# FFN routing rewritten: plain fp32 logits in four 32-column groups, one transpose for the scores and one for the combine weights, a block-diagonal select operand

## The chip, the cores and the metric

The kernel runs on one NeuronCore of one Trainium2 chip. The metric is the device time of one execution in microseconds. Below, PE is TensorE, DVE is VectorE, ACT is ScalarE, POOL is GpSimd and SP is SyncE.

## The reference: what is computed

Input x is 16 x 256 tokens of 128 features, 4096 tokens in all. The layer is FFN, then attention, then FFN again, and both FFNs use the same weights:

```
x = x + 0.5 * ffn(layernorm(x));  x = x + attention(layernorm(x));  x = x + 0.5 * ffn(layernorm(x))

ffn(x):                                          # per token, 16 experts, 4 groups of 4
    scores  = sigmoid(x @ gate_kernel)           # 128 -> 16
    choice  = scores + gate_bias
    best 2 of 4 groups by the sum of their two best, then the best 4 experts in them
    combine = 2.5 * chosen / sum(chosen)         # 16 weights per token, 12 of them zero
    y       = sum over experts e of combine[e] * (silu(x @ w_gate[e]) * (x @ w_up[e])) @ w_down[e]
    y      += (silu(x @ sw_gate) * (x @ sw_up)) @ sw_down      # shared part, width 128
```

Each expert is 64 wide. Attention is a linear attention with exponential random features, 16 heads of 8. The change does not touch it.

## The kernel before, in words

**Tiling.** The tokens are cut into 8 chunks of 512 (4 tiles of 128 tokens). A chunk goes through 9 blocks, j = 0 to 8: blocks 0 to 7 hold two experts each (128 hidden columns) and block 8 is the shared part. Weights and activations are held as a high and a low fp32r part, so each product is three passes (`three_passes`, L1261 to L1263: high x high, low x high, high x low) of 512 columns: gate into PSUM bank pG (L1261 to L1263, T0 for j = 8), up into pU (pC for j = 8), and, three blocks later, down into pY. The combine weights of a pair of experts are spread over its 128 hidden rows by one more product, pC = sel_r x combine_t (L1362).

**Element-wise work of a block.** ACT: silu_g from pG (L600), later gated_hi (`copy`, L538). DVE: weighted = pC * silu_g (L964), gated = pU * weighted (L1000). POOL: gated_lo (L437). Bank pC is single, so PE starts pC(j+1) only once weighted(j) has read it.

**Routing, spread between the blocks.** For the chunk after next (f+2): DVE statistics at j = 2, normalised xn at j = 3 (L795); PE transposes xn into bank T1 at j = 5 (L1269); ACT copies x_hi at j = 6 (`x_hi_part`); DVE forms x_lo after block 5 (L802); PE makes the logits at j = 6 (`logits`, three passes with the 16 gate columns padded to 128); ACT makes the sigmoid at j = 8 (`scores`, L551), with a table load ahead of it and another behind it for silu. For the next chunk: at j = 0 PE transposes the scores to token rows (`scores_to_tokens`, L1281), DVE runs 20 small routing steps during j = 0 to 7 and ends with combine_s (L940, L942), PE transposes it at j = 0 of that chunk (`transpose_combine`, L1287) and ACT copies it to combine_t (`combine_copy`, L538).

**Order.** Each engine's program is written out by hand; every engine runs its own list in order and waits on semaphores. In each FFN chunk 0 stands apart, chunks 1 to 5 are a hardware loop, chunks 6 and 7 stand apart. Only chunks 0 to 5 prepare a chunk f+2. Chunk 7 routes nothing. The first two chunks of each FFN have their logits ahead of it, in the banks of pG (FIRST_BANKS); those of the second FFN lie in the last rows of attention.

## Time and profile before

| | |
|---|---|
| three runs | 711.38, 712.95, 713.17 us; median 712.95 |
| profiled execution | span 710.5 us from first to last instruction; a time of its own beside the span is not given |
| busy share | PE 86%, DVE 84%, ACT 61%, POOL 57% |
| mean granted TensorE clock | 0.992 |
| FFN 1, attention, FFN 2 | about 0 to 230, 230 to 506, 506 to 710 us |

A row of a timeline gives start, length, engine, line, operation, output and inputs, count, and in brackets the idle time of the engine before it with what ended that. Matmuls overlap: a 512-column pass is listed with 0.39 us while the next starts 0.23 us later. A three-pass product of T, x_hi and gk is the logits.

### The profile page before, as it was taken

To read this page: it belongs to the slowest core of one execution; us is meant where nothing else is said; L and a number is where in the kernel's file an instruction comes from. 1 tells how busy PE (TensorE), PEld (TensorE's weight loads), DVE (VectorE), ACT (ScalarE), POOL (GpSimd) and SP (SyncE) were. 2 spreads that over 40 slices of the span, in tenths; PEclk is the share of its full clock that TensorE was granted. 3 is DMA by queue.
4 is the path that set the end of the run, shared out by engine and by line. 5 is a ranking of instruction groups with operands and counts; after the bars stand their busy time and mean duration, and the time that the engine had idled before them with its cause. 6 is when DMAs were issued, how large, how long until landed. Compare 5 with 4: busy or idle time off the path is not lost.

```text
span 710.5 us, 13025 instructions
## 1 busy us (share of the span) xinstructions
PE 609.3 (86%) x3264; PEld 487.2 (69%) x3264; DVE 597.9 (84%) x1572; ACT 431.1 (61%) x756; POOL 404.9 (57%) x426
## 2 busy tenths in 40 slices
PE   2689999999989778788888888877889999999997
PEld 1467777877867567676777677676667777777875
DVE  3898889889886689888999988988799889889873
ACT  4355664665655567677776676675455664665653
POOL 3455446545546566777677677776145545545554
PEclk9999999999999899999999999999999999999999
DMA  5200000000000000000000000000000000000000
GB/s 189 80 1 1 1 0 0 0 0 0 0 1 0 1 1 1 0 0 0 0 0 0 0 0 0 0 1 0 1 0 1 15 15 15 0 15 15 1 16 30
DMA packets 5882, 7.17 MB, mean 10 GB/s; under 512 B 856, under 2 KB 5344, under 8 KB 5856
## 3 DMA queue, kind: packets, MB, share of 16 engines
q1 hardware_dynamic: 5424, 5.10, 2.3%
q10 hardware_dynamic: 432, 1.77, 0.7%
q8 instruction: 11, 0.18, 0.1%
q14 instruction: 15, 0.12, 0.1%
HBM read 4.77 MB, written 2.10 MB: 10 GB/s over the span
## 4 chain that ended last, share of the span: by engine, by line
PE 38%; DVE 37%; issue 12%; POOL 7%; ACT 2%; DVEq 2%; DMA 1%; POOLq 0%; ACTq 0%
DVE x_hi L1112 5%; POOL gated_lo L437 5%; DVE xn L795 5%; DVE stack L1075 4%; PE pC L1362 3%; PE pG L1261 3%; PE pG L1263 2%; PE pG L1262 2%; PE pU L1263 2%; PE pU L1261 2%; PE pU L1262 2%; PE pY L1261 2%; PE pY L1263 2%; PE pY L1262 2%; DVE stats L782 2%
## 5 line engine op out<-in xcount | busy, mean ns | idle before, releaser
L437 POOL TENSOR_TENSOR gated_lo<-gated,gated_hi 128x512 fp32r<-128x512 f32 x144 | 185.1, 1290 | 194.8 <-ACT gated_hi L538 193.7
L600 ACT ACTIVATE silu_g<-pG 128x512 f32<-128x512 f32 x128 | 76.3, 596 | 88.2 <-PE pG L1263 85.1
L538 ACT ACTIVATE gated_hi<-gated 128x512 fp32r<-128x512 f32 x144 | 90.7, 630 | 58.7 <-DVE gated L1000 54.9
L964 DVE TENSOR_TENSOR weighted<-pC,silu_g 128x512 f32<-128x512 f32 x128 | 87.3, 682 | 34.4 <-PE pC L1362 16.1
L490 POOL TENSOR_TENSOR x_hi<-silu_g,x_lo 128x512 fp32r<-128x512 f32 x64 | 87.6, 1369 | 5.3
L1000 DVE TENSOR_TENSOR gated<-pU,weighted 128x512 f32<-128x512 f32 x128 | 87.4, 682 | 1.2
L1362 PE MATMUL pC<-combine_t,sel_r 128*128 (+1 forms) x128 | 52.8, 412 | 14.1 <-DVE weighted L964 12.7
L487 POOL TENSOR_SCALAR x_lo<-silu_g 128x512 fp32r<-128x512 f32 x64 | 44.7, 699 | 33.3 <-PE pC L1263 27.3
L1261 PE MATMUL pY<-gated_hi,w_hi 128*128 128x512 f32 x144 | 57.3, 398 | 1.6 <-POOL gated_lo L437 1.5
L1263 PE MATMUL pY<-gated_hi,w_lo 128*128 128x512 f32 x144 | 56.7, 394 | 0.0
L1262 PE MATMUL pY<-gated_lo,w_hi 128*128 128x512 f32 x144 | 56.6, 393 | 0.0
L1261 PE MATMUL pG<-x_hi,w_hi 128*128 (+1 forms) x128 | 54.9, 429 | 0.0
L795 DVE TENSOR_SCALAR xn<-X,meanvar,rstd 128x128 f32 (+1 forms) x96 | 51.4, 592 | 2.5 <-POOL rstd L395 2.5
L1261 PE MATMUL pU<-x_hi,w_hi 128*128 (+1 forms) x128 | 52.5, 410 | 0.3 <-DVE gated L1000 0.2
L1263 PE MATMUL pG<-x_hi,w_lo 128*128 (+1 forms) x128 | 51.4, 401 | 0.0
L1263 PE MATMUL pU<-x_hi,w_lo 128*128 (+1 forms) x128 | 51.1, 400 | 0.0
L1262 PE MATMUL pU<-x_lo,w_hi 128*128 (+1 forms) x128 | 51.0, 398 | 0.0
L1262 PE MATMUL pG<-x_lo,w_hi 128*128 (+1 forms) x128 | 50.9, 397 | 0.0
L1112 DVE TENSOR_TENSOR x_hi<-exp_k,x_lo 128x512 fp32r<-128x512 f32 x64 | 47.6, 785 | 3.6 <-ACT x_lo L538 3.6
L1436 PE MATMUL T<-ident,stack 128*104 128x128 f32 x256 | 35.1, 280 | 13.6 <-DVE stack L1102 12.4
L680 ACT ACTIVATE silu_g<-pG 128x512 f32<-128x512 f32 x64 | 36.9, 613 | 13.1 <-PE pG L1469 11.9
L1362 PEld LDWEIGHTS pC<-combine_t,sel_r 128*128 128x128 f32 x128 | 24.2, 189 | 27.5 <-DVE weighted L964 19.4
(190 smaller groups left out, 1668.2 us busy)
## 6 DMA issues: line engine op xcount, KB each, us to landing
X<-x_dram SPq DMA_DIRECT2D x8, 256.0 KB, 2.7
out_dram<-X SPq DMA_DIRECT2D x8, 256.0 KB, 2.1
exp_k<-wall_dram ACTq DMA_DIRECT2D x1, 576.0 KB, 4.9
silu_g<-wall_dram ACTq DMA_DIRECT2D x1, 576.0 KB, 6.1
gated<-wall_dram ACTq DMA_DIRECT2D x1, 576.0 KB, 9.2
kv_t<-pair_sel_dram SPq DMA_DIRECT2D x1, 512.0 KB, 8.9
wqkv_sb<-wqkv_dram SPq DMA_DIRECT2D x1, 192.0 KB, 2.7
rf_raw<-rft_dram SPq DMA_DIRECT2D x12, 2.0 KB
```

What stands on the lines that cost most here:

```text
L437: nc.gpsimd.tensor_tensor(gated_lo[:, j % 3], gated[:, j % 3], gated_hi[:, j % 3].bitcast(F32), ALU.subtract).then_inc(gated_lo_done, 1)
L490: nc.gpsimd.tensor_tensor(q_lo[:, cols], exp_q[:, cols], q_hi[:, cols].bitcast(F32), ALU.subtract).then_inc(q_lo_done, 1)
L538: return nc.scalar.activation(o, i, ACT.Copy)
L600: nc.scalar.activation(silu_g[:, j % 4], pG[:, j % 2], ACT.Silu).then_inc(silu_done, 1)
L795: last = nc.vector.tensor_scalar(xn[:, t * H:(t + 1) * H], X[:, ds(x0 + t * H, H)], meanvar[:, t, 0:1], rstd[:, t:t + 1], ALU.subtract, AL ...
L964: tt(weighted[:, j % 2], pC[:], silu_g[:, j % 4], ALU.mult).then_inc(s_used, 1)
L1000: tt(gated[:, j % 3], up, factor, ALU.mult).then_inc(gated_done, 1)
L1112: tt(k_lo[:, cols], exp_k[:, cols], k_hi[:, cols].bitcast(F32), ALU.subtract).then_inc(k_lo_done, 1)
L1261: nc.tensor.matmul(o, w_h, x_h, start=start, stop=False)
L1262: nc.tensor.matmul(o, w_h, x_l, start=False, stop=False)
L1263: return nc.tensor.matmul(o, w_l, x_h, start=False, stop=stop)
L1362: nc.tensor.matmul(pC[:], sel_r[:, j * P:(j + 1) * P], combine_t[:, cols], start=True, stop=True).then_inc(c_ready, 1)
```

## The change

- Logits: x is also copied in full fp32 to `xt_sb` (one more ACT copy in `x_hi_part`), and four plain fp32 matmuls of 128 columns, one for each tile of tokens, put 32 output rows each (16 used) at rows 32t of one [128, 128] block. gk_hi, gk_lo and the DVE subtraction are gone. In a chunk the logits stand at j = 7, not j = 6.
- Scores: sigmoid on 128 columns instead of 512, then one transpose instead of four.
- Combine weights: combine_s is [128, 4 x 32], one transpose instead of four; `combine_copy` then makes four copies of 32 rows x 128 columns into the diagonal blocks of combine_t, which is now one [128, 512] buffer zeroed once. sel_r holds its 32 rows four times, loaded by four DMAs.

```diff
+TS = 2 * EXPERTS
-GK_CONSTS = 6
+GK_CONSTS = 5
-        gk_hi = sb("gk_hi", [P, P], F32R)
-        gk_lo = sb("gk_lo", [P, P], F32R)
+        gk = sb("gk", [P, TS])
-        combine_t = sb("combine_t", [P, CHUNKS * CT], F32R)
+        combine_t = sb("combine_t", [P, CT], F32R)
+        xt_sb = sb("xt_sb", [P, CT])
-        scores_t = sb("scores_t", [P, CT])
+        scores_t = sb("scores_t", [P, P])
-        combine_s = sb("combine_s", [P, TILES, P], F32R)
+        combine_s = sb("combine_s", [P, TILES, TS], F32R)
-            sp.dma_start(sel_raw[:], pair_sel).then_inc(small_loaded, 16)
+            for t in range(TILES):
+                sp.dma_start(sel_raw[t * TS:(t + 1) * TS, :], pair_sel[0:TS, :]).then_inc(sel_loaded, 16)
-                steps.link(nc.gpsimd.memset(combine_s[:].bitcast(F32), 0.0))
+                steps.link(nc.gpsimd.memset(combine_t[:].bitcast(F32), 0.0))
...
             def x_hi_part(f, c, p, bank=T1[:]):
                 act.wait_ge(xt_ready, p + (1 + XT_CREDIT))
-                copy(x_hi[:, ds(c * CT, CT)], bank).then_inc(xhi_ready, 1)
+                if not isinstance(f, int) or f > 0:
+                    act.wait_ge(logits_ready, f)
+                copy(x_hi[:, ds(c * CT, CT)], bank)
+                copy(xt_sb[:], bank).then_inc(xhi_ready, 1)
...
-                nc.scalar.activation(scores_t[:], bank, ACT.Sigmoid).then_inc(scores_ready, 1)
+                nc.scalar.activation(scores_t[:], bank[:, 0:P], ACT.Sigmoid).then_inc(scores_ready, 1)
             def combine_copy(f, c):
                 act.wait_ge(combine_tok_t, f + 1)
-                copy(combine_t[:, ds(c * CT, CT)], T1[:]).then_inc(combine_t_ready, 1)
+                if isinstance(f, int) and f == 0:
+                    act.wait_ge(const_step, ROUTE_CONSTS)
+                for t in range(TILES):
+                    rows = slice(t * TS, (t + 1) * TS)
+                    last = copy(combine_t[rows, t * P:(t + 1) * P], T1[rows, 0:P])
+                last.then_inc(combine_t_ready, 1)
...
-            dve.wait_ge(small_hi_ready, 1)
-            tt(gk_lo[:, 0:EXPERTS], gk_raw[:], gk_hi[:, 0:EXPERTS].bitcast(F32), ALU.subtract).then_inc(small_lo_ready, 1)
...
             def logits(f, c, bank=T1[:]):
                 pe.wait_ge(xlo_ready, f + 1)
-                cols = ds(c * CT, CT)
-                three_passes(bank, gk_hi[:], gk_lo[:], x_hi[:, cols], x_lo[:, cols]).then_inc(logits_ready, 1)
+                for t in range(TILES):
+                    last = nc.tensor.matmul(bank[t * TS:(t + 1) * TS, 0:P], gk[:], xt_sb[:, t * P:(t + 1) * P],
+                                            start=True, stop=True, tile_position=(0, t * TS))
+                last.then_inc(logits_ready, 1)
 
             def scores_to_tokens(f, bank=T1[:]):
                 pe.wait_ge(scores_ready, f + 1)
-                for t in range(TILES):
-                    last = nc.tensor.transpose(bank[:, t * P:(t + 1) * P], scores_t[:, t * P:(t + 1) * P], ident[:])
-                last.then_inc(scores_tok_ready, 1)
+                nc.tensor.transpose(bank[:, 0:P], scores_t[:], ident[:]).then_inc(scores_tok_ready, 1)
 
             def transpose_combine(f):
                 pe.wait_ge(combine_ready, f + 1)
-                for t in range(TILES):
-                    last = nc.tensor.transpose(T1[:, t * P:(t + 1) * P], combine_s[:, t, :].bitcast(F32), ident[:])
-                last.then_inc(combine_tok_t, 1)
+                nc.tensor.transpose(T1[:, 0:P], combine_s[:].rearrange("p t s -> p (t s)").bitcast(F32),
+                                    ident[:]).then_inc(combine_tok_t, 1)
...
-                        if j == 6 and nxt2:
+                        if j == 7 and nxt2:
                             logits(f + 2, c + 2)
```

PE, the end of block 6 in the loop, before: the last pass of down, the logits, and the gate and first up pass of block 7. T is bank T1.

```order
198 L1263 MATMUL pY<-gated_hi,w_lo 128x512
199 L1261 ISA
200 L1261 MATMUL T<-x_hi,gk_hi 128x512
201 L1262 REGISTER_ALU
202 L1262 MATMUL T<-x_lo,gk_hi 128x512
203 L1263 MATMUL T<-x_hi,gk_lo 128x512
204 L1261 MATMUL pG<-x_hi,w_hi 128x512
205 L1262 MATMUL pG<-x_lo,w_hi 128x512
206 L1263 MATMUL pG<-x_hi,w_lo 128x512
207 L1343 REGISTER_ALU
208 L1261 MATMUL pU<-x_hi,w_hi 128x512
```

PE, the same place and on to the end of block 7, in the changed kernel (its line numbers are its own; T ahead of x_hi,w_hi is bank T0, block 8).

```order
191 L1272 MATMUL pY<-gated_hi,w_lo 128x512
192 L1270 MATMUL pG<-x_hi,w_hi 128x512
193 L1271 MATMUL pG<-x_lo,w_hi 128x512
194 L1272 MATMUL pG<-x_hi,w_lo 128x512
...
200 L1370 MATMUL pC<-combine_t,sel_r 128x512
201 L1270 MATMUL pY<-gated_hi,w_hi 128x512
202 L1271 MATMUL pY<-gated_lo,w_hi 128x512
203 L1272 MATMUL pY<-gated_hi,w_lo 128x512
204 L1285 MATMUL T<-xt_sb,gk 32x128 x4
205 L1270 MATMUL T<-x_hi,w_hi 128x512
```

The logits stand one whole block (gate, up, pC, down) later, ahead of block 8.

ACT, from gated_hi(6) to the end of the loop body, before.

```order
84 L538 ACTIVATE gated_hi<-gated 128x512 [waits down_done,gated_done]
85 L547 REGISTER_ALU
86 L551 ACT_TABLE_LOAD [waits scores_tok_ready]
87 L551 ACTIVATE scores_t<-T 128x512 [waits logits_ready]
88 L603 ACT_TABLE_LOAD [waits gated_done]
89 L603 ACTIVATE silu_s<-T 128x512 [waits g_ready]
90 L538 ISA [waits combine_tok_t]
91 L538 ACTIVATE combine_t<-T 128x512
92 L564 REGISTER_ALU
93 L538 ACTIVATE gated_hi<-gated 128x512 [waits down_done,gated_done]
```

The same place in the changed kernel.

```order
91 L539 ACTIVATE gated_hi<-gated 128x512 [waits down_done,gated_done]
92 L552 REGISTER_ALU
93 L556 ACT_TABLE_LOAD [waits scores_tok_ready]
94 L556 ACTIVATE scores_t<-T 128x128 [waits logits_ready]
95 L614 ACT_TABLE_LOAD [waits gated_done]
96 L614 ACTIVATE silu_s<-T 128x512 [waits g_ready]
97 L539 ACTIVATE combine_t<-T 32x128 [waits combine_tok_t]
98 L539 ACTIVATE combine_t<-T 32x128 x3
99 L575 REGISTER_ALU
100 L539 ACTIVATE gated_hi<-gated 128x512 [waits down_done,gated_done]
```

The sigmoid is a quarter as wide, one copy has become four, and in both programs the wait for the logits is on the sigmoid, behind the table load.

## Rows read from the trace of the kernel before

**Rows 1.** Page, busy time by engine, and the chain that ended last.

```profile
PE 609.3 (86%) x3264; PEld 487.2 (69%) x3264; DVE 597.9 (84%) x1572; ACT 431.1 (61%) x756; POOL 404.9 (57%) x426
...
PE 38%; DVE 37%; issue 12%; POOL 7%; ACT 2%; DVEq 2%; DMA 1%; POOLq 0%; ACTq 0%
```

**Rows 2.** Windows, one loop chunk: length, then busy us (instructions) by engine, clock, DMA.

```profile
103.90:129.20 25.30, 23.74 (x110) 18.68 (x109) 22.45 (x63) 15.44 (x25) 12.87 (x11) 1.00 0.00 0
```

**Rows 3.** Timeline of PE in that chunk.

```profile
103.85 0.60 PE L1287 MATMUL T<-ident,combine_s 128*128 128x128 f32 x4
104.20 0.47 PE L1261 MATMUL pU<-x_hi,w_hi 128*128 x1
...
118.64 0.50 PE L1362 MATMUL pC<-combine_t,sel_r 128*128 x1 [0.97 <-DVE weighted L964]
118.98 0.39 PE L1261 MATMUL pY<-gated_hi,w_hi 128*128 128x512 f32 x1
...
123.21 0.49 PE L1261 MATMUL T<-x_hi,gk_hi 128*128 x1 [0.58 <-DVE x_lo L802]
...
124.01 0.39 PE L1261 MATMUL pG<-x_hi,w_hi 128*128 x1
...
129.13 0.60 PE L1287 MATMUL T<-ident,combine_s 128*128 128x128 f32 x4
```

**Rows 4.** Timeline of ACT across the end of that chunk.

```profile
124.97 0.60 ACT L600 ACTIVATE silu_g<-pG 128x512 f32<-128x512 f32 x1 [2.14 <-PE pG L1263]
125.47 0.62 ACT L538 ACTIVATE gated_hi<-gated 128x512 fp32r<-128x512 f32 x1
126.11 1.28 ACT L551 ACT_TABLE_LOAD   x1
127.40 0.60 ACT L551 ACTIVATE scores_t<-T 128x512 f32<-128x512 f32 x1
128.02 1.28 ACT L603 ACT_TABLE_LOAD   x1
...
129.87 0.60 ACT L538 ACTIVATE combine_t<-T 128x512 f32 x1
130.36 0.62 ACT L538 ACTIVATE gated_hi<-gated 128x512 fp32r<-128x512 f32 x1
130.88 0.59 ACT L600 ACTIVATE silu_g<-pG 128x512 f32<-128x512 f32 x1
```

**Rows 5.** Timeline of DVE in that chunk and across its end.

```profile
108.99 1.06 DVE L830 TENSOR_TENSOR g_top<-pair_hi 128x16 f32<-128x16 f32 x1
...
122.41 0.66 DVE L802 TENSOR_TENSOR x_lo<-T,x_hi 128x512 f32 x1
...
123.59 0.68 DVE L964 TENSOR_TENSOR weighted<-pC,silu_g 128x512 f32<-128x512 f32 x1
...
124.63 0.69 DVE L1000 TENSOR_TENSOR gated<-pU,weighted 128x512 f32<-128x512 f32 x1
...
128.69 0.23 DVE L942 TENSOR_TENSOR combine_s<-combine,combine_s 128x64 fp32r<-128x64 f32 x1
...
131.69 0.69 DVE L964 TENSOR_TENSOR weighted<-pC,silu_g 128x512 f32<-128x512 f32 x1 [1.06 <-ACT silu_g L600]
```

**Rows 6.** Groups: line, engine, shapes, count, busy us, mean ns, idle.

```profile
L551 ACT ACTIVATE scores_t<-T 128x512 f32<-128x512 f32 x12 | 7.2, 598 | 0.1
...
L652 ACT ACTIVATE ln_n<-n,norm_least 128x64 f32<-128x64 f32 x16 | 6.2, 390 | 0.0
...
L538 ACT ACTIVATE gk_hi<-gk_raw 128x16 fp32r<-128x16 f32 x1 | 0.2, 215 | 2.1 <-DMA gk_raw<-gate_k_dram 2.1
...
L1429 PE MATMUL T<-wqkv_sb,x_t 128*128 128x384 f32 x64 | 28.0, 522 | 16.5 <-DVE qk_r L1106 16.1 <-ACT qk_r L538 0.3
```

**Rows 7.** Timeline, POOL in the same chunk; DVE in the last chunk.

```profile
108.73 1.29 POOL L437 TENSOR_TENSOR gated_lo<-gated,gated_hi 128x512 fp32r<-128x512 f32 x1 [0.42 <-ACT gated_hi L538]
...
683.71 0.69 DVE L964 TENSOR_TENSOR weighted<-pC,silu_g 128x512 f32<-128x512 f32 x1 [1.84 <-PE pC L1362]
```

More of the change, by code:

```diff
@@ L214, in macaron_kernel @@
         small_loaded = sem("small_loaded")
+        sel_loaded = sem("sel_loaded")
         rf_zeroed = sem("rf_zeroed")
@@ L404, in constants @@
                                                    fill=1.0, base=0, pattern=[[-1, P]], channel_multiplier=1))
-                steps.link(nc.gpsimd.memset(gk_hi[:].bitcast(F32), 0.0))
-                steps.link(nc.gpsimd.memset(gk_lo[:].bitcast(F32), 0.0))
+                steps.link(nc.gpsimd.memset(gk[:], 0.0))
                 assert steps.n == GK_CONSTS
@@ L516, in _ @@
             ffn(0, 0)
-            pool.wait_ge(small_loaded, 16 * 5)
+            pool.wait_ge(small_loaded, 16 * 4)
             attention(pool, row)
@@ L738, in _ @@
             act.wait_ge(const_step, GK_CONSTS)
-            copy(gk_hi[:, 0:EXPERTS], gk_raw[:]).then_inc(small_hi_ready, 1)
+            copy(gk[:, 0:EXPERTS], gk_raw[:]).then_inc(small_hi_ready, 1)
             x_hi_part(0, 0, 0, FIRST_BANKS[0])
@@ L818, in route_scores @@
                 tt(sfc[:].rearrange("p (t e) -> p t e", t=TILES),
-                   bank.rearrange("p (t e) -> p t e", t=TILES)[:, :, 0:EXPERTS],
+                   bank[:, 0:P].rearrange("p (t e) -> p t e", t=TILES)[:, :, 0:EXPERTS],
                    gb_rows[:].unsqueeze(1).broadcast_to((P, TILES, EXPERTS)), ALU.add).then_inc(sfc_ready, 1)
@@ L1361, in chunk @@
                             pe.wait_ge(s_used, m0 + (j + S_CREDIT))
-                            nc.tensor.matmul(pC[:], sel_r[:, j * P:(j + 1) * P], combine_t[:, cols], start=True,
+                            nc.tensor.matmul(pC[:], sel_r[:, j * P:(j + 1) * P], combine_t[:], start=True,
                                              stop=True).then_inc(c_ready, 1)
@@ L1602, in _ @@
             transpose_x(0, FIRST_BANKS[0], TILES)
-            pe.wait_ge(small_lo_ready, 1)
+            pe.wait_ge(small_hi_ready, 1)
             logits(0, 0, FIRST_BANKS[0])
```

7 lines of the change are left out of this document (3 added, 4 removed).

## The prediction

> **What bounds the kernel now.** I read the page first: PE 86% and DVE 84% busy, and a chain that ended last with 38% on PE and 37% on DVE [rows 1]. A mean over stages does not say which of two nearly full engines sets the pace, so next comes one loop chunk. It is 25.3 us long (the transpose of combine_s starts at 103.85 and again at 129.13, 25.28 later [rows 3]); PE is busy 23.74, DVE 22.45, ACT 15.44, POOL 12.87 [rows 2]. So PE idles 1.6 us and DVE 2.85. The reader is to see where. PE waits 0.97 for weighted ahead of pC at 118.64, and 0.58 for x_lo ahead of the logits at 123.21 [rows 3]: both times for DVE. DVE, in turn, waits 1.06 for silu_g of block 0 at 131.69 [rows 5], and ahead of that silu_g ACT has a stretch without a pause: gated_hi(6) at 125.47, table load, scores, table load, silu_s, combine_t, gated_hi(7), silu_g(0) at 130.88 [rows 4].
>
> That gives a ring which runs once a chunk and touches PE at one point only. From weighted(0) DVE works on with the routing steps between the blocks to gated(6) at 124.63 [rows 5]; gated_hi(6) follows on ACT, then the stretch of rows 4, then the next weighted(0). The point where PE enters is silu_g(7) at 124.97, which waited for pG(7) (started 124.01, behind the logits) and so holds gated_hi(6) to 125.47 [rows 3, 4].
>
> DVE's busy time in the ring has waits for POOL in it: g_top, 16 elements, took 1.06 us, from 108.99 to 110.05, while POOL's gated_lo ran from 108.73 to 110.02 [rows 5, 7]. These waits end when POOL ends, and POOL starts from gated_hi; PE's speed does not enter. The Trainium skill ("SBUF — State Buffer", section "SBUF: two separate sides") says that a DVE operation with two SBUF inputs and a GpSimd operation that reads SBUF lock each other out for a whole instruction. The trace agrees (110.05 against 110.02), and by that rule shorter PE work gives DVE none of this time back.
>
> **The change part by part, one loop chunk.**
>
> *PE.* Four transposes take 0.35 to the next start (103.85 to 104.20), and the pass behind them is listed with 0.47 instead of 0.39 [rows 3]: 0.43 for a group. One alone is 0.09 + 0.08, so each of two groups gives 0.26. The old logits take 123.21 to 124.01, 0.80, ahead of which the 0.58 wait goes. The new ones are plain fp32, each matmul in two records: 32 such matmuls of 384 columns show as x64 [rows 6]. At the spacing of a transpose of the same 128 columns, 0.09, which is the nearest row [rows 3], the eight records take 0.70 one after another, 0.8 with the restart behind them; if the four groups run side by side, 0.2; at a third of the 0.522 listed for 384 columns, and a restart on either side, 1.6. I take 0.8, so the matmuls themselves give nothing. The Trainium skill ("TensorEngine Tiling (Array Packing)", section "Tiling Modes") says that column tiles work independently, but also that changing the tiling mode drains the array, which speaks against a group placed between two full-width streams. No row shows either; by the first the logits would be near 0.2 us, by the second each switch adds about what the pass behind the transposes shows.
>
> PE therefore frees 0.58 + 2 x 0.26 = about 1.1 us a chunk. What is late next? With the logits gone from j = 6, pG(7) starts at 124.01 - 0.80 - 0.58 = 122.6, and pC(7), six passes of 0.23 later, would be due at 124.0. (A pass takes 0.34 to the next start behind a wait, 118.64 to 118.98, and the logits' other two (0.80 - 0.34) / 2 = 0.23 [rows 3].) But pC(7) needs weighted(6), which DVE runs from 123.59 to 124.27, behind x_lo (122.41) and the addition of y [rows 5]; so it starts at 124.3. From there to the transpose of combine_s come down in block 7, the logits, block 8's gate, up and down, and the next gate, 15 passes: 124.3 + 0.34 + 15 x 0.23 + 0.8 = 128.9. combine_s ends at 128.92 [rows 5]. So PE arrives when it may, and the 1.1 us are waits for DVE or not needed. ACT takes the transposed weights up behind silu_s, at about 129.4, so PE may be 0.2 late without harm.
>
> *ACT, the ring.* Three edits.
> - silu_g(7) no longer waits behind the logits, so gated_hi(6) starts right behind gated(6), which ends at 124.63 + 0.69 = 125.32 [rows 5]: 125.34 instead of 125.47, **-0.13**.
> - The sigmoid has 128 columns. A 16-column operation takes 0.215 [rows 6], a 512-column one 0.60 [rows 4]: 0.78 ns a column, so 0.30 for 128. The second table load does not overlap it (127.40 + 0.60, load at 128.02 [rows 4]), so the whole **-0.30** counts. The first load waits for nothing that moves, as its wait is for the transposed scores, and the logits, ready at about 124.3 + 0.34 + 0.7 + 0.8 = 126.1, come before it ends at 127.3.
> - combine_t in four copies of 128 columns. One of 512 took 0.49 to the next start (129.87 to 130.36), 0.11 less than its length [rows 4]. Four of 0.30 less 0.11 each make 0.76 to 0.80: **+0.29**. Bounds: four of 0.215 - 0.11, 0.42 (-0.07); four of 0.39, the dearest small row [rows 6], without overlap, 1.56 (+1.07). I take the line between the 16- and the 512-column row, as they are the same operation. The Trainium skill ("ScalarE: Activation LUTs", section "What ACT_TABLE_LOAD costs") gives 186 ns + 0.833 ns a column and an overlap of about 93 ns; its 0.20 a copy would make the term +0.31, and the trace's 0.60 and 0.11 agree.
>
> Sum of the ring: -0.13 - 0.30 + 0.29 = -0.14 a chunk, to -0.2 if the copies are a little cheaper. I use **-0.15**. There are 12 sigmoids from bank T1 [rows 6], one at each boundary where both table loads stand: 12 x 0.15 = **-1.8 us**.
>
> *The other edits of the loop.* The xt_sb copy adds 0.5 to ACT at j = 6. x_lo now waits for it, but x_lo's row at 122.41 has no idle time ahead of it [rows 5], DVE comes to it from its own work: nothing. Without that cover x_lo and weighted(6) would be up to 0.5 late. The single buffer combine_t adds no wait: the copy follows the transpose, which PE issues behind the last pC of the chunk before. The added wait for the previous logits on ACT is met a chunk earlier.
>
> *Chunks without routing.* In the last chunk of each FFN DVE waits for PE (1.84 ahead of weighted at 683.71 [rows 7]), so PE's shorter transpose counts: 2 x 0.26 = **-0.5**. In chunk 6 of each DVE is the pace, nothing.
>
> *The start of each FFN.* Here all is one chain. At the first, xt_sb adds 0.5 ahead of x_lo and of the weight copies behind it; the sigmoid gives 0.3, the transposes 0.26 each or twice that at the low clock, gk_lo's DVE operation and one memset lie beside waits, the four copies cost 0.3, and the logits are between 0.2 and 1.6 against 0.80, or the double of all three. At the second the routing on DVE covers most. I take **-0.3** each, between -1.2 and +1.0. The four DMAs of sel_r move the same bytes and their user is far behind; POOL and SP keep the rest of their order.
>
> Sum: -1.8 - 0.5 - 0.6 = -2.9 us, span 707.6. The execution profiled has a span of 710.5, the median of the runs is 712.95; what lies around the span (2.4 us by the median) does not change, so I set the sum against the median: 712.95 - 2.9 = **710.0 us**.
>
> **The rivals.**
> - *PE is the pace after all, and its gain counts in every chunk.* For it: PE is the fullest engine and heads the chain [rows 1]; DVE has 2.85 us to give [rows 2]. Against it: both waits of PE are for DVE. Price: 12 x 1.1 + 1.1 = 14.3 with the logits at 0.8, so 698.7; part of it gives 703 to 707.
> - *The four copies cost more than they save, on the ring.* Place: ACT between silu_s and gated_hi(7). It turns at 0.92 us for the four (0.49 + 0.13 + 0.30), 0.23 each; at 0.30 each without overlap they are 1.2, the ring +0.28, 12 x 0.28 - 1.1 = +2.3, and at 0.39 each 1.56, +0.64, 12 x 0.64 - 1.1 = +6.6. With 1.4 as its middle: +0.48, +4.7, 717.6. Against it: the overlap of 0.11 shows between all neighbours in rows 4 that wait for nothing.
> - *The change does what it says and nothing comes of it.* The ring's gain of 0.15 is small beside its terms; copies at 0.22 each and starts at zero give 712.95 - 0.8 = 712.1. Logits of 1.2 us would do the same: PE would arrive 0.4 late, of which 0.2 count, and eat the gain.
>
> **How the numbers follow.** A measurement of this kernel tells 0.3%, 2.1 us, from no change. Forecast 0.53 (of it 0.44 under 710.8, 0.09 above); PE sets the pace in whole or part 0.13; copies dearer 0.13, of it 0.12 beyond 2.1 us; nothing 0.21. So faster 0.44 + 0.13 = 0.57, slower 0.12, within 0.3% the other 0.31. The forecast's own range is 708 to 712 (copies 0.15 to 0.22 each, starts -1.2 to +0.3). The range for 8 in 10 takes in most of the first rival's partial cases and the lower half of the second: 701 to 716.
>
> **What would show it.** In the changed trace, by step: a loop chunk of 25.1 us; PE busy some 0.5 to 1 us less in it and idle more; no wait for x_lo, but a new one of PE ahead of pC(7) and perhaps ahead of the transpose of combine_s; the sigmoid at 0.30; the four copies at 0.8 to the next gated_hi; eight records for the logits within 0.8. Wrong would be: a chunk of 24.3 or less (first rival), four copies over 0.92 or a chunk over 25.4 (second), silu_g(0) waiting for PE.

## The result, and the profile after

The changed kernel is slower: 718.93 us median of four runs (718.64 to 721.04) against 712.61 of the kernel before in the same session (711.38 to 713.17), a ratio of 1.0096 with a 95% interval of 1.0075 to 1.0117. The profiled execution took 718.83 us, its span is 716.8 against 710.5. The forecast was 710.0, with a range of 701 to 716.

The page of the changed kernel, with two of the groups whose idle time moved (busy time by engine; the chain that ended last; then group, busy us, mean ns, idle before it and its releaser), and the same two groups before:

```profile
PE 606.7 (85%) x3248; PEld 465.8 (65%) x3248; DVE 599.4 (84%) x1571; ACT 439.0 (61%) x820; POOL 405.6 (57%) x425
...
DVE 40%; PE 25%; issue 18%; POOL 7%; ACT 6%; DVEq 2%; DMA 1%; POOLq 0%; ACTq 0%
...
L975 DVE TENSOR_TENSOR weighted<-pC,silu_g 128x512 f32<-128x512 f32 x128 | 87.2, 682 | 40.4 <-ACT silu_g L611 29.2
...
L1370 PE MATMUL pC<-combine_t,sel_r 128*128 128x512 f32 x128 | 57.9, 453 | 24.3 <-DVE weighted L975 20.2
```

```profile
L964 DVE TENSOR_TENSOR weighted<-pC,silu_g 128x512 f32<-128x512 f32 x128 | 87.3, 682 | 34.4 <-PE pC L1362 16.1
...
L1362 PE MATMUL pC<-combine_t,sel_r 128*128 (+1 forms) x128 | 52.8, 412 | 14.1 <-DVE weighted L964 12.7
```

Beside [rows 1] PE is 2.6 us less busy, ACT 7.9 us more, with 64 instructions more, and PE's share of the chain fell from 38% to 25% while ACT's rose from 2% to 6%. The page points at the engine: ahead of weighted DVE now waits 29.2 us for ACT's silu_g, where before its largest wait was 16.1 us for PE's pC.

The start of the transpose of combine_s marks every chunk. The differences of the marks say where the 6.3 us went:

| stretch | before | after | difference |
|---|---|---|---|
| start of the span to the first transpose of combine_s | 28.25 | 28.39 | +0.14 |
| FFN1, to the transpose of the last chunk (7 chunks) | 174.73 | 176.68 | +1.95 |
| last chunk of FFN1, attention, start of FFN2 | 303.00 | 307.07 | +4.07 |
| first chunk of FFN2 | 25.60 | 24.21 | -1.39 |
| FFN2, to the transpose of the last chunk (6 chunks) | 149.74 | 151.48 | +1.74 |
| the rest | 29.18 | 28.97 | -0.21 |

A loop chunk is 25.59 us long in place of 25.28. ACT across its end, in the changed kernel (timeline; start, length, engine, line, operation; compare [rows 4]):

```profile
126.92 0.63 ACT L539 ACTIVATE gated_hi<-gated 128x512 fp32r<-128x512 f32 x1 [1.39 <-DVE gated L1011]
127.56 1.28 ACT L556 ACT_TABLE_LOAD   x1
128.86 0.28 ACT L556 ACTIVATE scores_t<-T 128x128 f32<-128x128 f32 x1
129.15 1.28 ACT L614 ACT_TABLE_LOAD   x1
130.45 0.60 ACT L614 ACTIVATE silu_s<-T 128x512 f32<-128x512 f32 x1
130.94 1.09 ACT L539 ACTIVATE combine_t<-T 32x128 fp32r<-32x128 f32 x4
132.06 0.63 ACT L539 ACTIVATE gated_hi<-gated 128x512 fp32r<-128x512 f32 x1
132.71 0.60 ACT L611 ACTIVATE silu_g<-pG 128x512 f32<-128x512 f32 x1
```

The reader is to go down the starts. gated_hi(6) waits for gated(6) alone and starts as soon as that ends, as forecast. From scores to the next table load it is 0.29, where it was 0.62. From the first combine copy to gated_hi(7) it is 1.12, where it was 0.49: four operations at 0.28 each, with nothing of the 0.11 that neighbours in [rows 4] overlap. And from gated_hi(7) to silu_g(0) it is 0.65, where it was 0.52. DVE's weighted(0) follows silu_g(0).

PE in the same chunk (timeline; compare [rows 3]):

```profile
125.89 0.50 PE L1370 MATMUL pC<-combine_t,sel_r 128*128 128x512 f32 x1 [0.40 <-DVE weighted L975]
...
127.01 0.43 PE L1285 MATMUL T<-xt_sb,gk 128*32 128x128 f32 x8
127.37 0.50 PE L1270 MATMUL T<-x_hi,w_hi 128*128 x1
127.70 0.39 PE L1271 MATMUL T<-x_lo,w_hi 128*128 x1
...
130.43 0.33 PE L1295 MATMUL T<-ident,combine_s 128*128 128x128 f32 x1
130.51 0.49 PE L1270 MATMUL pU<-x_hi,w_hi 128*128 x1
```

The wait for x_lo is gone and one of 0.40 stands ahead of pC(7) instead. The eight logits records take 0.36 to the next start, the single transpose 0.08.

### The profile page after: what moved, and what is told of

Its sections match the earlier page's. It is cut to its first block, busy times and chain, and to the rows that moved or that the text cites. A ratio compares the mean times of both kernels' runs of the same rounds, so it can differ in the third digit from the quotient of the medians.

```text
span 716.8 us, 13033 instructions
## 1 busy us (share of the span) xinstructions
PE 606.7 (85%) x3248; PEld 465.8 (65%) x3248; DVE 599.4 (84%) x1571; ACT 439.0 (61%) x820; POOL 405.6 (57%) x425
## 4 chain that ended last, share of the span: by engine, by line
DVE 40%; PE 25%; issue 18%; POOL 7%; ACT 6%; DVEq 2%; DMA 1%; POOLq 0%; ACTq 0%
DVE x_hi L1123 5%; POOL gated_lo L438 5%; DVE xn L806 4%; DVE weighted L975 4%; DVE stack L1086 4%; PE pC L1370 3%; DVE stats L793 2%; PE T L1437 2%; POOL rstd L397 2%; DVE gated L1011 2%; PE T L1507 2%; DVE qk_r L1117 2%; PE pY L1270 2%; PE pY L1272 1%; PE pY L1271 1%
## 5 line engine op out<-in xcount | busy, mean ns | idle before, releaser
L975 DVE TENSOR_TENSOR weighted<-pC,silu_g 128x512 f32<-128x512 f32 x128 | 87.2, 682 | 40.4 <-ACT silu_g L611 29.2
L1370 PE MATMUL pC<-combine_t,sel_r 128*128 128x512 f32 x128 | 57.9, 453 | 24.3 <-DVE weighted L975 20.2
```

What stands on the lines that cost most here:

```text
L975: tt(weighted[:, j % 2], pC[:], silu_g[:, j % 4], ALU.mult).then_inc(s_used, 1)
L1370: nc.tensor.matmul(pC[:], sel_r[:, j * P:(j + 1) * P], combine_t[:], start=True, stop=True).then_inc(c_ready, 1)
```

## Experiments

Sixteen kernels were run, each beside runs of the kernel before on the same chip; its median was 712.24 us for e1 to e4, 713.10 for e5 to e8, 712.42 for e9 to e12 and 712.56 for e13 to e16, so kernels of different groups are best compared by their ratios. In each, the chunk's length is the distance of two transposes of combine_s in a loop. The edits are to the changed kernel unless said otherwise. e3, e9, e10 and e16 leave out the zeros outside the diagonal blocks of combine_t, and e13 leaves out three of the four groups of combine weights; they stand for their time alone.

**e1: the combine weights as before, the rest as changed.**

```diff
-        combine_s = sb("combine_s", [P, TILES, TS], F32R)
+        combine_s = sb("combine_s", [P, TILES, P], F32R)
-                for t in range(TILES):
-                    rows = slice(t * TS, (t + 1) * TS)
-                    last = copy(combine_t[rows, t * P:(t + 1) * P], T1[rows, 0:P])
-                last.then_inc(combine_t_ready, 1)
+                copy(combine_t[:], T1[:]).then_inc(combine_t_ready, 1)
```

(and four transposes in place of one)

> The changed kernel with the combine weights as before: combine_s 128 wide, four transposes, one copy of 512 columns; logits, scores and xt_sb stay as changed. Theory A (the four copies are what costs): copies to the next gated_hi(7) fall from 1.12 back to 0.49, a loop chunk from 25.59 to about 24.95 to 25.1, with 16 such places the whole near 709 us, below the kernel before, and the half-clock stretch at 213.5 in the last chunk of FFN1 goes. Rival B (the copies only stand in for another limit, PE or DVE, since they are one of several near-equal paths): chunk 25.2 to 25.3 as before, 713 to 715. Rival C (the xt_sb copy, the order of the logits or the start of FFN2 costs the 6 us): over 716.

Measured: 708.07 us, ratio 0.9941 (0.9924 to 0.9959), chunk 25.00. Theory A: the copies cost the kernel its gain, and without them the change is faster than the kernel before. ACT in it (timeline):

```profile
127.57 0.60 ACT L611 ACTIVATE silu_s<-T 128x512 f32<-128x512 f32 x1
128.24 0.60 ACT L539 ACTIVATE combine_t<-T 128x512 fp32r<-128x512 f32 x1
128.73 0.62 ACT L539 ACTIVATE gated_hi<-gated 128x512 fp32r<-128x512 f32 x1
129.25 0.59 ACT L608 ACTIVATE silu_g<-pG 128x512 f32<-128x512 f32 x1
```

Copy to gated_hi(7) is 0.49 again and gated_hi(7) to silu_g(0) 0.52. Between silu_s and the copy it is 0.67 and not 0.49: ACT now waits 0.18 for PE's four transposes, which end at 127.55 + 0.66.

**e2: the kernel before with the combine part alone** (combine_s 32 wide, one transpose, the four copies, one combine_t).

> The kernel before with the combine part alone: combine_s 32 wide, one transpose, four copies, one combine_t for all chunks. Theory A: each boundary gains 0.63 on ACT and nothing on PE: chunk 25.28 + 0.6 = 25.9, 16 places, 721 to 723 us. Rival B (PE's saving of 0.26 a chunk counts): chunk 25.5 to 25.6, 716 to 718. Rival C: no dearer than before, 712 to 714.

Measured: 723.63 us, ratio 1.0159 (1.014 to 1.0178), chunk 26.02. Theory A, from the other side: this one edit costs 0.74 a chunk, somewhat more than the 0.6 expected, since gated_hi(7) to silu_g(0) grows here too, to 0.66.

**e3: one copy of 512 columns behind the single transpose.**

```diff
-                for t in range(TILES):
-                    rows = slice(t * TS, (t + 1) * TS)
-                    last = copy(combine_t[rows, t * P:(t + 1) * P], T1[rows, 0:P])
-                last.then_inc(combine_t_ready, 1)
+                copy(combine_t[:].rearrange("p (t n) -> p t n", t=TILES),
+                     T1[:, 0:P].unsqueeze(1).broadcast_to((P, TILES, P))).then_inc(combine_t_ready, 1)
```

> The changed kernel with one ACT copy of 128 x 512 that reads the transposed bank's 128 columns four times over; the zeros outside the diagonal blocks are left out. One transpose on PE, one copy on ACT. Theory A: like the changed kernel with the old combine part, within 1 us of it (PE's three transposes fewer, 0.26 a chunk, lie in waits): 708 to 710. Rival B (PE's saving counts): 3 to 4 us below that run. Copy to next gated_hi 0.49 in both.

Measured: 704.99 us, ratio 0.9891 (0.9871 to 0.9912), chunk 24.81. That is 3.1 us below e1, where theory A had said within 1 us: PE's shorter transpose does count, as ACT's copy waited for it in e1. It counts through ACT's wait (0.18 in e1, and the chunk is 0.19 shorter), not as PE time: 12 x 0.19 is 2.3 of the 3.1.

**e4: eight copies of 64 columns** in place of four of 128.

> The changed kernel with eight copies of 32 x 64 in place of four of 32 x 128. If a short copy is held by a floor of its own (issue of about 0.27 whatever the columns): eight take 2.16, a boundary +1.07, chunk 26.6 to 26.7, whole near 736. If it goes by columns (0.268 less 64 x 0.78 ns = 0.22 each): 1.75, +0.66, chunk 26.2, near 729. If the cost is hidden: within 2 us of the changed kernel.

Measured: 721.66 us (1.0107 to 1.0149 of before), chunk 25.80. All three expectations missed: eight copies take 1.33 to gated_hi(7), only 0.21 more than four, so neither a floor of 0.27 a copy nor a price by columns holds. The two halves of one row group cost hardly more than the whole. The single copies of the second and third row group (partitions 32 and 64) and gated_hi behind all eight show where the time goes:

```profile
130.83 0.21 ACT L539 ACTIVATE combine_t<-T 32x64 fp32r<-32x64 f32 x1
130.96 0.20 ACT L539 ACTIVATE combine_t<-T 32x64 fp32r<-32x64 f32 x1
131.17 0.22 ACT L539 ACTIVATE combine_t<-T 32x64 fp32r<-32x64 f32 x1
131.29 0.20 ACT L539 ACTIVATE combine_t<-T 32x64 fp32r<-32x64 f32 x1
...
131.85 0.63 ACT L539 ACTIVATE gated_hi<-gated 128x512 fp32r<-128x512 f32 x1
```

Between two copies of one group it is 0.12 to 0.13, so they overlap by 0.08 or more, though they begin at partition 32 or 64; from a group to the next it is 0.21, the whole length. So beginning at another partition than 0 is not what costs; going to another first partition is.

**e5: the four copies on DVE**, behind the split of combine_s, ahead of gated(8).

```diff
+            def combine_copy(f):
+                dve.wait_ge(combine_tok_t, f + 1)
+                for t in range(TILES):
+                    rows = slice(t * TS, (t + 1) * TS)
+                    last = nc.vector.tensor_copy(combine_t[rows, t * P:(t + 1) * P], T1[rows, 0:P])
+                last.then_inc(combine_t_ready, 1)
```

> The changed kernel with the four copies of 32 x 128 on DVE, behind the split of combine_s in block 7 (ahead of gated(8)), in place of ACT. One transpose on PE as changed. In the run with one wide copy DVE idles 0.71 at that place, waiting for silu_s. Theory A (ACT's stretch is the ring): the stretch loses all of the copies, so beside the one-wide-copy kernel another 0.2 to 0.5 a chunk goes: chunk 24.4 to 24.6, 700 to 703 us. Rival B (four short operations are as dear on DVE, and DVE has no room for them): gated(8) and weighted(0) come 0.4 or more late, chunk 24.9 to 25.2, 706 to 711. Rival C (PE waits for the copies at pC(0)): PE shows a new wait ahead of pC(0).

Measured: 716.9 us, ratio 1.007 (1.0049 to 1.0091), chunk 25.46. Rivals B and C together, and dearer than B's 706 to 711. DVE in it (timeline):

```profile
130.08 1.19 DVE L945 CAST combine_t<-T 32x128 fp32r<-32x128 f32 x4 [0.42 <-PE T L1302]
131.30 0.69 DVE L1017 TENSOR_TENSOR gated<-pC,silu_s 128x512 f32<-128x512 f32 x1
132.75 0.69 DVE L981 TENSOR_TENSOR weighted<-pC,silu_g 128x512 f32<-128x512 f32 x1 [0.76 <-PE pC L1377]
```

Four copies take 1.22 here too, behind a wait of 0.42 for the transpose; gated(8) is late by them, and pC(0), which shares its bank with gated(8), is late by that. ACT's stretch was shorter and did not set the end any more.

**e6: e5, and at the start of FFN2 the xt_sb copy behind x_lo.**

```diff
+                if late:
+                    copy(x_hi[:, ds(c * CT, CT)], bank).then_inc(xhi_ready, 1)
+                    act.wait_ge(xlo_ready, f + 1)
+                    copy(xt_sb[:], bank).then_inc(xt_copied, 1)
+                    return
```

> As the kernel with the copies on DVE, and at the start of FFN2 alone x_lo follows the x_hi copy directly, with the xt_sb copy behind x_lo (both read one bank, so they stay in order), and the logits waiting for xt_sb. Theory A (the xt_sb copy ahead of x_lo delays DVE's chain at FFN2's start, and through it o_product): 0.5 to 1.5 us less than the kernel with the copies on DVE, all of it between 490 and 510 us. Rival B (the logits are what the start waits for, so the order of the two copies is nothing): within 0.3. Rival C (a different stretch at the half clock): the difference comes with a change in the granted clock in that window.

Measured: 716.29 us, ratio 1.0047 (1.003 to 1.0064); by the intervals not apart from e5. The last chunk of FFN1 to the first transpose of FFN2 is 1.09 shorter (304.70 against 305.79), and the chunk behind it 0.91 longer (25.23 against 24.32), with the clock at 0.67 in it from 510 to 512 us, where e5 has 1.00. Theory A at the start and C behind it (at half clock from 510.8 to 514.1, where e5 stays at 1.00); the sum is too small to tell.

**e7: five matmuls ahead of PE's wait for xn** in block 2 of the last chunk of FFN1.

```diff
                             if j == 2:
+                                for k in range(5):
+                                    nc.tensor.matmul(T1[:], w_block(w_hi, 0, 0), x_hi[:, cols], start=True, stop=True)
```

> The changed kernel with five more matmuls of 512 columns (into the free bank T1, results unused) ahead of PE's wait for xn in block 2 of the last chunk of FFN1, where PE idles 1.97 us and half the clock is granted from 213.5 to 216.9. Theory A (the idle time of PE makes the clock fall there, and the fall costs the last chunk 1.5 of its 1.86 us): five passes fill 1.2 us of the gap, the clock stays at full, the whole 1.0 to 1.7 us less than the changed kernel: 717.2 to 718.0. Rival B (the fall is not tied to that gap, or costs nothing beyond the waits for DVE): the clock falls as before or the time is within 0.4. Rival C: the fillers delay the transposes of xn, 0.3 to 1 us slower.

Measured: 717.12 us, ratio 1.0065 (1.0046 to 1.0084), 1.8 us below the changed kernel's median. Theory A. The changed kernel, PE at that place and a window behind it (window: length, busy us of PE, PEld, DVE, ACT, POOL, then the granted clock, DMA share and GB/s):

```profile
214.05 0.41 PE L1278 MATMUL T<-ident,xn 128*128 128x128 f32 x2 [1.97 <-DVE xn L806]
...
215.04 0.63 PE L1270 MATMUL pU<-x_hi,w_hi 128*128 128x512 f32 x1
215.47 0.63 PE L1271 MATMUL pU<-x_lo,w_hi 128*128 128x512 f32 x1
...
216.00:218.00 2.00, 2.00 (x6) 1.54 (x5) 0.94 (x3) 0.39 (x1) 1.47 (x2) 0.50 0.00 0
```

and the same in e7:

```profile
211.16 1.29 PE L1388 MATMUL T<-x_hi,w_hi 128*128 128x512 f32 x5
213.30 0.41 PE L1278 MATMUL T<-ident,xn 128*128 128x128 f32 x2 [0.84 <-DVE xn L806]
...
216.00:218.00 2.00, 2.00 (x9) 1.34 (x8) 1.28 (x3) 0.98 (x2) 1.83 (x3) 1.00 0.00 0
```

In the changed kernel the passes start 0.43 apart behind the wait, at a granted clock of 0.50, which is 1.2 GHz; with the fillers they start 0.23 apart at 1.00, 2.4 GHz. The stretch from this chunk's first mark to FFN2's is 305.58 in place of 307.07, 1.49 less. The transposes of xn themselves start no earlier (9.01 behind the chunk's mark, 8.98 in the changed kernel), so 1.5 of the 6.3 us is clock. The half clock runs from 214.9 to 218.3 here, behind the wait, and not from 213.5 as the expectations of e1 and e7 have it. The kernel before idles 1.61 at the same place and keeps the full clock. (The profiled spans differ by 2.2: the first chunk of FFN1, where the two programs are the same, was 24.38 long in e7 and 25.25 in the changed kernel. Over all the profiles it lies between 24.07 and 26.44, so a difference of 1 us between two single profiled spans need not come of an edit.)

**e8: the logits back in block 6.**

> The changed kernel with the logits back in block 6. If the later place gives 0.13 a chunk (silu_g(7) not behind the logits): chunk 25.59 to 25.6 + 0.1 to 0.2, 720 to 721.5. With logits that take only 0.36 and a later x_lo (behind xt_sb) PE waits ahead of them in block 6: up to +0.4 a chunk, 724. If place is nothing: within 1 us of 718.9.

Measured: 720.14 us, ratio 1.0098 (1.0077 to 1.012) beside 1.0096 for the changed kernel; chunk 25.60 against 25.59. The third case, by the ratio and by the chunk: with logits of 0.36 the place is nothing in the loop. From the start of gated(6) to that of gated_hi(6) it is 0.72 in both, against 0.84 before, so the 0.12 is gained with the logits in either block.

**e9: the four copies over all 128 partitions.**

```diff
-                    rows = slice(t * TS, (t + 1) * TS)
-                    last = copy(combine_t[rows, t * P:(t + 1) * P], T1[rows, 0:P])
+                    last = copy(combine_t[:, t * P:(t + 1) * P], T1[:, 0:P])
```

> The changed kernel with the four copies over all 128 partitions (four of 128 x 128 in place of 32 x 128); the zeros outside the diagonal blocks are left out. If the missing overlap comes of the 32 partitions: silu_s's copy to gated_hi(7) falls from 1.12 to about 0.8 (0.20 each) and the chunk from 25.59 to 25.2 or less, 713 us. If it comes of the 128 columns alone: 1.12 and 25.59 again, 718 to 720.

Measured: 709.59 us, ratio 0.9959 (0.9944 to 0.9973), chunk 25.00. The first case, with a larger gain than it said. Four times the partitions in the same number of instructions, and they take 0.63 in place of 1.12:

```profile
127.88 0.78 ACT L539 ACTIVATE combine_t<-T 128x128 fp32r<-128x128 f32 x4
128.51 0.67 ACT L539 ACTIVATE gated_hi<-gated 128x512 fp32r<-128x512 f32 x1
```

Here gated_hi starts 0.15 before the copies' listed end, while in the changed kernel it starts 0.03 after it. Neither count nor columns were what cost: it is the 32 rows, or where they begin. (Its clock fell at the wait for xn, as in the changed kernel: the third stretch of the table is 306.34 here and 304.62 in e13, of the same chunk length.)

**e10: two copies of 256 columns over the full height.**

> The changed kernel with two copies of 128 x 256 columns in place of four of 32 x 128 (zeros outside the diagonal blocks left out). Steps so far: one of 512 takes 0.49 to the next operation, four of 128 take 1.12, eight of 64 take 1.33. If each copy costs its columns at the rate of the long one and a part of its own that does not hide: (1.12 - 0.49) / 3 = 0.21 a copy more, two take 0.70, chunk 25.0 to 25.1, 708 to 709. If an operation of 256 columns still overlaps in full (0.39 listed less 0.11): 0.56, 24.9, 706 to 707.

Measured: 707.57 us, ratio 0.9932 (0.9915 to 0.9948), chunk 24.89, 0.53 for the two copies. The second case by the chunk and the copies; the whole is 0.6 above its range. Full-height copies overlap in full, and one more costs 0.04 to 0.05.

**e11: e1 with gated_hi(7) ahead of the combine copy on ACT.**

```diff
-                        if j == 8 and nxt:
-                            combine_copy(f + 1, c + 1)
                         if j >= 1:
                             hi_part(n0 + (j - 1), j - 1)
                         elif prev:
                             hi_part(n0 - 1, BLOCKS - 1)
+                        if j == 8 and nxt:
+                            combine_copy(f + 1, c + 1)
```

> The changed kernel with the old combine part (four transposes, one copy of 512) and, on ACT, gated_hi(7) ahead of the combine copy instead of behind it. In the run with the old combine part the copy starts 0.18 late, as it waits for PE's four transposes, while gated(7) has long been ready. Theory A (ACT's stretch sets the chunk): the 0.18 is filled with gated_hi(7), chunk 25.00 to 24.8 or 24.85, 12 times, about 706 us. Rival B (pC(0) now waits for the later copy, or PE is the pace): chunk 24.95 to 25.1, 707.5 to 709.

Measured: 707.72 us, ratio 0.9936 (0.9922 to 0.9949), chunk 24.93. Between the two: silu_g(0) comes 0.19 earlier, but weighted(0) has the release "1.13 <-PE pC": the copy is later by gated_hi(7), so pC(0) is the last to arrive.

**e12: e1 with the one wide copy on DVE.**

> The changed kernel with the old combine_s and four transposes, and the one copy of 512 columns on DVE behind the split of combine_s, ahead of gated(8), in place of ACT. Theory A: ACT's stretch is 0.49 + 0.18 shorter, DVE has 0.71 idle there and the copy takes 0.61; PE's pC(0) comes behind gated(8) and is now the later one: chunk 24.7 to 25.0, 704 to 708. Rival B (the transposes come 0.4 after combine_s, so the copy pushes gated(8) and pC(0) out by 0.5 or more): chunk 25.1 to 25.4, 709 to 712.

Measured: 711.41 us, ratio 0.9986 (0.9976 to 0.9996), chunk 25.17. Rival B.

**e13: four copies of 32 x 128, all on partitions 0 to 31.**

```diff
-                    rows = slice(t * TS, (t + 1) * TS)
-                    last = copy(combine_t[rows, t * P:(t + 1) * P], T1[rows, 0:P])
+                    last = copy(combine_t[0:TS, t * P:(t + 1) * P], T1[0:TS, 0:P])
```

> The changed kernel with four copies of 32 x 128 that all read and write partitions 0 to 31 (the other three groups of combine weights are left out). Four over the full height took 0.63 to gated_hi(7), the four of the changed kernel, which begin at partitions 0, 32, 64 and 96, took 1.12. If the height of 32 partitions costs the overlap: 1.12 again, chunk 25.59, 718 to 720. If the change of the first partition does: 0.63, chunk 25.0, 708.5 to 710.

Measured: 706.68 us, ratio 0.9912 (0.9892 to 0.9931), chunk 24.94:

```profile
128.19 0.60 ACT L613 ACTIVATE silu_s<-T 128x512 f32<-128x512 f32 x1
128.69 0.73 ACT L539 ACTIVATE combine_t<-T 32x128 fp32r<-32x128 f32 x4
129.31 0.62 ACT L539 ACTIVATE gated_hi<-gated 128x512 fp32r<-128x512 f32 x1
129.83 0.58 ACT L610 ACTIVATE silu_g<-pG 128x512 f32<-128x512 f32 x1
```

Same shape, same count, same engine, same bank as in the changed kernel; only the first partition stays at 0. The four take 0.62, and gated_hi(7) to silu_g(0) is 0.52. The second case, 1.8 us below its range. So it is not the height of 32 rows, and with e4, where copies at 32 and 64 overlap their neighbour of the same group, it is the change of the first partition from one copy to the next (0, 32, 64, 96, and back to 0 for gated_hi). The 0.13 behind gated_hi(7) belongs to it as well.

**e14: four full-height copies with a scale that is 1 in 32 rows and 0 in the others**, so that the values stay.

```diff
-                    rows = slice(t * TS, (t + 1) * TS)
-                    last = copy(combine_t[rows, t * P:(t + 1) * P], T1[rows, 0:P])
+                    last = nc.scalar.activation(combine_t[:, t * P:(t + 1) * P], T1[:, 0:P], ACT.Copy,
+                                                scale=row_mask[:, t:t + 1])
```

> The changed kernel with four copies over all 128 partitions, each with a scale that is 1 in its 32 rows and 0 in the others, so that the diagonal blocks come out as in the changed kernel. If a scale from SBUF costs nothing beside the copy: as the four full-height copies, 0.63 to gated_hi(7), chunk 25.0, 708.5 to 710.5 with five more memsets at the start. If each instruction with such a scale waits for its read: 0.05 to 0.1 a copy more, chunk 25.2 to 25.4, 711 to 715.

Measured: 714.9 us, ratio 1.0033 (1.0022 to 1.0045), chunk 25.36. The second case:

```profile
129.51 1.13 ACT L567 ACTIVATE combine_t<-T,row_mask 128x128 fp32r<-128x128 f32 x4
130.51 0.65 ACT L542 ACTIVATE gated_hi<-gated 128x512 fp32r<-128x512 f32 x1
```

1.00 for the four against 0.63 in e9, so (1.00 - 0.63) / 4 = 0.09 for each scale read from SBUF. The Trainium skill ("ScalarE: Activation LUTs", section "What ACT_TABLE_LOAD costs") says that each pointer operand adds about 93 ns. By that figure four add an estimated 0.37, and the trace agrees. The cure gives back about two thirds of the loss against the kernel before (ratio 1.0033 in place of 1.0096).

**e15: e11 with the late xt_sb copy of e6.**

> The changed kernel with the old combine part, gated_hi(7) ahead of the copy, and at the start of FFN2 the xt_sb copy behind x_lo. With the copies on DVE the same edit took 1.1 us from the start of FFN2, of which the first chunk lost 0.9. If that is so here: 707.2 to 707.9, within 0.5 of the kernel without it (707.7). If the start's gain stays: 706.4 to 706.9.

Measured: 705.75 us, ratio 0.9905 (0.9889 to 0.9921), the fastest kernel here that leaves nothing out, 1% under the kernel before and 1.8% under the changed one. It is 2.0 us under e11, more than either case: the third stretch is 303.06 against 305.23, and the chunk behind it the same (24.05, 24.04). Why the start gives so much for a copy of 0.5, DVE in e11 and then in e15 (timeline; x_lo ends ahead of them, at 488.75 behind a wait for xt_sb in e11 and at 488.39 behind one for x_hi in e15):

```profile
490.91 1.31 DVE L1164 TENSOR_TENSOR kv_own<-kv_sum,head_mask 128x256 f32<-128x256 f32 x1
492.25 0.59 DVE L1169 CAST kv_hi<-kv_own 128x256 fp32r<-128x256 f32 x1
492.88 1.45 DVE L1170 TENSOR_TENSOR kv_lo<-kv_own,kv_hi 128x256 fp32r<-128x256 f32 x1
```

```profile
490.54 0.45 DVE L1170 TENSOR_TENSOR kv_own<-kv_sum,head_mask 128x256 f32<-128x256 f32 x1
491.02 1.24 DVE L1175 CAST kv_hi<-kv_own 128x256 fp32r<-128x256 f32 x1
492.30 0.71 DVE L1176 TENSOR_TENSOR kv_lo<-kv_own,kv_hi 128x256 fp32r<-128x256 f32 x1
```

In e11 POOL's x_hi part began before kv_own and again before kv_lo (the first two rows); in e15 it began behind kv_own and before kv_hi (the third):

```profile
490.67 1.26 POOL L491 TENSOR_TENSOR x_hi<-silu_g,x_lo 128x512 fp32r<-128x512 f32 x1
...
492.78 1.26 POOL L491 TENSOR_TENSOR x_hi<-silu_g,x_lo 128x512 fp32r<-128x512 f32 x1
...
490.80 1.31 POOL L492 TENSOR_TENSOR x_hi<-silu_g,x_lo 128x512 fp32r<-128x512 f32 x1
```

kv_own, 0.45 long when it begins ahead of POOL, takes 1.31 behind it and ends 0.29 after it; kv_lo, 0.71 and 1.45, ends 0.29 after it too. kv_hi does the opposite, 0.59 in e11 and 1.24 in e15, where it is the one behind POOL. The three together are 0.95 shorter. x_lo 0.36 earlier lets DVE begin kv_own ahead of POOL. It looks like the lock between the two engines that the prediction read in [rows 5, 7], met at another place: a delay of half a microsecond changes which operations collide.

That is not the whole gain. Counted from the mark of the last chunk of FFN1, x_lo starts 0.48 earlier in e15, kv_lo ends 1.44 earlier, and the transpose of combine_s comes 2.17 earlier. In the last 0.73 of it the granted clock differs as well: 0.50 from 493.0 to 499.8 in e11, 6.8 us, and from 492.6 to 496.0 in e15, 3.4 us. No run separates the clock there. e6 made the same exchange of collisions (kv_own 0.47 in place of 1.32), and then lost its gain at the half clock in the chunk behind.

**e16: e5 over the full height.**

> The kernel with four combine copies on DVE, over all 128 partitions in place of 32 each (zeros outside the diagonal blocks left out). On DVE the four of 32 x 128 took 1.22 to gated(8), 0.30 each. If the loss of overlap at 32 rows or at a change of the first partition is common to both engines: 0.16 to 0.2 each, chunk 25.46 to about 25.0. If it is ScalarE's alone: 1.22 and 25.46 again.

Measured: 710.35 us, ratio 0.9969 (0.9957 to 0.9981), chunk 25.03. Common to both engines: four copies take 0.80 (129.17 to gated(8) at 129.97) in place of 1.22.

e16 changes height and first partition at once; on DVE the two were not taken apart.

**One number for the loop.** With the new logits and scores the chunk follows the stretch from silu_s to silu_g(0) on ACT, plus 23.33 (from the changed kernel, 25.59 - 2.26):

| kernel | silu_s to silu_g(0) | 23.33 + it | chunk measured |
|---|---|---|---|
| changed | 2.26 | - | 25.59 |
| e4, eight of 32 x 64 | 2.49 | 25.82 | 25.80 |
| e14, four masked | 2.01 | 25.34 | 25.36 |
| e1, old combine | 1.68 | 25.01 | 25.00 |
| e9, four of 128 x 128 | 1.64 | 24.97 | 25.00 |
| e13, four on rows 0 to 31 | 1.64 | 24.97 | 24.94 |
| e10, two of 128 x 256 | 1.54 | 24.87 | 24.89 |
| e3, one of 128 x 512 | 1.49 | 24.82 | 24.81 |
| e11, gated_hi first | 1.49 | 24.82 | 24.93, pC(0) is last |
| e5, copies on DVE | 1.01 | 24.34 | 25.46, pC(0) is last |

The ring of the prediction was the right one, and it holds to 0.03 until pC(0) takes over.

## Why the prediction was wrong

**The term that failed: the four combine copies.** The prediction put them at 0.76 to 0.80 to the next gated_hi, +0.29 a chunk, each 0.30 long less 0.11 of overlap. Their length was nearly right (265 ns mean). The overlap was none, so the four took 1.12, +0.63, and the step behind gated_hi(7) grew by 0.13, which no term held. e13 shows that the working would have been near enough (0.62) for copies that stay on one set of partitions; every neighbour in [rows 4] from which the 0.11 was read begins at partition 0, and so the rows could not show this price. The bound in the prediction, four at 0.39 without overlap (+1.07), did contain it, and its second rival, copies dearer than 0.92 with a chunk over 25.4, is what happened. It was given 0.13, with the overlap of 0.11 "between all neighbours in rows 4" as the evidence against it. That was evidence on another kind of neighbour.

**Point by point.**
- gated_hi(6) no longer held by silu_g(7), -0.13: right in size. From the start of gated(6) to that of gated_hi(6) it is 0.72 in place of 0.84. But e8, with the logits back in block 6, has 0.72 too: it comes of logits that are short and wait for nothing, not of their place.
- The sigmoid of 128 columns, -0.30: 0.28 long, 0.33 less to the table load. Right.
- Not in the sum: the kernel before has 0.56 from silu_s to the combine copy [rows 4], where the changed one has 0.49, since its single transpose is ready in time: -0.07. e3 against e1 (3.1 us) shows that PE's shorter transpose is worth more once ACT waits for it; the prediction costed it at nothing in the loop.
- The ring by its measured parts: -0.12 for gated_hi(6), -0.33, -0.07, +0.63 and +0.13 make +0.24; DVE's steps from silu_g(0) to gated(6) are 0.04 longer, and the two table loads with their neighbours are 0.01 longer each. The measured difference is 25.59 - 25.28, +0.31 a chunk. Forecast -0.15. Over the 12 boundaries this is +3.7 in place of -1.8, 5.5 of the 9.2 us between forecast (-2.9) and measurement (+6.3).
- The logits within 0.8: they took 0.36, between the side-by-side case (0.2) and one after another (0.70). Nothing hung on it, as PE waits for DVE in either case.
- PE's 1.1 us turn into waits ahead of pC(7) and for combine_s: right; pC(7) waits 0.40 and the x_lo wait is gone.
- The last chunk of each FFN, -0.5 together. For FFN1 wrong in sign: from the mark to attention's first transposes of stack it was 28.64 (202.98 to 231.62) and is 30.50 (205.07 to 235.57), +1.86. The four copies make the first part: weighted(0), which PE's pC released 2.40 behind the mark, is released 2.79 behind it by ACT's silu_g, +0.39. The rest came at PE's wait for xn, which grew from 1.61 to 1.97 and behind which the clock was granted at half; e7 gives this part as 1.5 us. No term of the sum held the clock, and no rival did. For FFN2, -0.21 to the end of the span, the size that was forecast.
- The starts, -0.3 each within -1.2 and +1.0. The first is +0.14. The second is the rest of the +4.07, 2.2, of which the next chunk gives 1.39 back. The prediction said that DVE's routing covers most of it; but x_lo waits for the xt_sb copy there. DVE before (first two rows) and changed:

```profile
490.34 0.69 DVE L802 TENSOR_TENSOR x_lo<-pG,x_hi 128x512 fp32r<-128x512 f32 x1 [1.88 <-ACT x_hi L538]
494.92 0.71 DVE L1162 TENSOR_TENSOR kv_lo<-kv_own,kv_hi 128x256 fp32r<-128x256 f32 x1
...
494.79 0.69 DVE L813 TENSOR_TENSOR x_lo<-pG,x_hi 128x512 fp32r<-128x512 f32 x1 [2.35 <-ACT xt_sb L539]
499.62 1.45 DVE L1173 TENSOR_TENSOR kv_lo<-kv_own,kv_hi 128x256 fp32r<-128x256 f32 x1
```

  From the mark of the last chunk of FFN1 (202.98 and 205.07), x_lo starts 2.36 later, 0.50 beyond the 1.86 from there: the xt_sb copy. kv_lo ends 3.35 later, 0.99 more: the collisions with POOL, which fall as in e11 (kv_own 1.31), where the kernel before has them as in e15 (0.43). The last 0.72 of the 4.07 come behind that, where the clock is granted at half from 498.2 to 505.0, while the kernel before keeps it until 507.6 and has 3.4 us of half clock in the next chunk, which the changed kernel has not. That would account for the 1.39 that come back (e6, at half clock in that chunk, is 0.91 longer there than e5, which is not). "x_lo's row has no idle time ahead of it" was read in the loop and held in the loop alone.
- The third rival's sum: with copies at 0.22 the ring is -0.04, so 12 x 0.04 + 0.5 is 1.0 and not 0.8. It changes nothing here.

The expectation on the whole is put right by e1: with the combine part taken out, the other edits bring 712.24 to 708.07, -4.2 us.

**What stays open.** Why the copies at another first partition lose the overlap, and why the 0.13 comes one operation later, is not shown; only that both go when the first partition stays. Of the clock, the wait's length does not decide alone: it fell behind waits of 1.86 (e9), 1.92 (e14), 1.93 (e8), 1.97 and 1.98 (e4), and kept behind 1.61 to 1.83 and behind 1.90 (e2). What of the 0.72 behind kv_lo at the start of FFN2, and of the 1.39 in the chunk after it, is clock is read from where the half clock lies and was not tested by a run.

## What to carry to other kernels

Before splitting one operation into several on partition groups, look for rows of neighbours that do change their first partition; rows of neighbours that all begin at partition 0 do not price it. A saving of small operations elsewhere is soon paid back if the split stands in the one stretch that sets the period; here that stretch, silu_s to silu_g(0), gave the chunk to 0.03 us in seven kernels beside the one from which the rest was taken. And an edit that is hidden in the loop is to be read again at each place outside it where the same helper is called, with what it pushes into a lock or a slower clock.
